# Expert products as three fp32r parts, with twelve row buffers and the first two pairs transposed inside the gather

**Trace summary.** One profiled execution on the slowest core, in us unless ns is written; L12 is line 12 of the kernel. 1 busy time (PEld: TensorE's weight loads), 2 busy tenths in 40 slices (PEclk: granted clock), 3 DMA queues, 4 the chain that ended last, 5 costly groups with the idle time before them and its releaser, 6 DMA issues.

```text
span 777.9 us, 16465 instructions
## 1 busy us (share of the span) xinstructions
PE 706.9 (91%) x5389; PEld 601.3 (77%) x5389; DVE 515.4 (66%) x1214; ACT 416.3 (54%) x962; POOL 409.4 (53%) x445
## 2 busy tenths in 40 slices
PE   5889898968999998999899899998998897999995
PEld 3566665657997998798787677887785675999994
DVE  5788868699549756986499642453799241656665
ACT  4678758648569547972045445442254445444431
POOL 3004777577788779500267777100277766244432
PEclk9999999989999999999789999999699999999998
DMA  9512654302322270000255666300078865799997
GB/s 288 203 41 76 185 170 143 109 15 102 106 76 76 87 221 8 2 2 3 64 155 172 191 205 208 97 0 0 22 229 251 275 204 170 240 293 288 318 307 222
DMA packets 96894, 113.24 MB, mean 146 GB/s; under 512 B 8908, under 2 KB 87352, under 8 KB 96568
## 3 DMA queue, kind: packets, MB, share of 16 engines
q1 hardware_dynamic: 83000, 74.43, 33.0%
q0 software_dynamic: 13824, 37.91, 13.4%
HBM read 59.71 MB, written 52.59 MB: 144 GB/s over the span
## 4 chain that ended last, share of the span: by engine, by line
PE 68%; DVE 11%; DMA 5%; ACT 4%; issue 4%; POOL 3%; SPq 3%; DVEq 0%; ACTq 0%; POOLq 0%
PE pYb L1758 11%; PE qb L1580 7%; PE bank L1691 5%; PE bank L1683 4%; PE pU L1818 3%; PE pP L1809 3%; PE pYb L1746 3%; PE bank L1678 3%; PE bank L1729 3%; PE pP L1783 2%; DVE Vr L1370 2%; POOL ys L868 2%; PE bank L1701 2%; PE tx L1571 2%; PE pPT L1849 2%
## 5 line engine op out<-in xcount | busy, mean ns | idle before, releaser
L868 POOL DMA_INDIRECT ys<-xs x144 | 150.5, 1045 | 80.9 <-ACT xs L916 48.6
L1758 PE MATMUL pYb<-we_sb,xsT 128*128 x576 | 147.6, 398 | 5.7 <-issue 3.6
L727 POOL DMA_INDIRECT rows<-ring,place x128 | 126.6, 989 | 43.7 <-issue 42.4
L1758 PEld LDWEIGHTS pYb<-we_sb,xsT 128*128 128x128 f32 x576 | 103.1, 195 | 31.8 <-issue 20.5
L916 ACT ACTIVATE xs<-pYb,xs 128x256 f32<-128x256 f32 x144 | 60.5, 471 | 87.2 <-PE pYb L1758 87.2
L1580 PE MATMUL qb<-wq,qx 128*128 128x392 f32 x256 | 91.3, 506 | 5.9 <-DVE qkv L1168 5.8
L1370 DVE SCALAR_TENSOR_TENSOR Vr<-bank,twoI 128x512 f16<-128x512 f32 x123 | 74.7, 679 | 12.3 <-PE bank L1678 12.3
L1580 PEld LDWEIGHTS qb<-wq,qx 128*128 128x128 f32 x256 | 48.0, 195 | 40.2 <-issue 9.0
L916 ACT ACTIVATE xsT<-pYb 128x512 f32<-128x512 f32 x72 | 43.0, 598 | 62.1 <-PE pYb L1746 62.0
L897 POOL TENSOR_TENSOR xin<-xin,yin 128x1024 f32<-128x1024 f32 x16 | 38.5, 2404 | 63.2 <-DMA xin<-in_x 57.9
L916 ACT ACTIVATE Xr<-bank 128x512 f16<-128x512 f32 x100 | 56.8, 611 | 13.8 <-PE bank L1691 11.4
(11 more groups left out here) (242 smaller groups left out, 1598.6 us busy)
## 6 DMA issues: line engine op xcount, KB each, us to landing
xs<-rows SPq DMA_DIRECT2D x144, 129.0 KB, 3.0
yin<-ys SPq DMA_DIRECT2D x32, 512.0 KB, 5.8
ring<-in_x SPq DMA_DIRECT2D x16, 512.0 KB, 8.7
xin<-in_x SPq DMA_DIRECT2D x16, 512.0 KB, 6.5
out<-obuf SPq DMA_DIRECT2D x16, 512.0 KB, 3.6
v_dram<-qkv SPq DMA_DIRECT2D x16, 256.0 KB
GR<-v_dram SPq DMA_DIRECT2D x16, 256.0 KB
ys<-xs POOLq DMA_INDIRECT x144, 3.3
```

The source lines that it names most:

```text
L727: gp.indirect_dma_start(rows[r], bass.IndirectOffsetOnAxis(ap=place[:, q, r, t:t + 1], axis=0), ring[q % 3][:, t, columns(r)], None).then_ ...
L868: gp.indirect_dma_start(ys[r], bass.IndirectOffsetOnAxis(ap=xs[slot][:, t, id_of(r)].bitcast(I32), axis=0), xs[slot][:, t, x_of(r)], None) ...
L1758: ins = mm(pYs[n % 2][:, t], xsT[n % 2][:, t, c], we_sb[:, c, bass.ds(at, D)], start=(c == 0), stop=(c == DC - 1))
```

**Starting point.**

- median of 3 runs: 779.95 us (777.84 to 780.94)
- profiled execution, its own time: 779.68 us
- profiled execution, span: 777.9 us
- busy: TensorE, its weight loads: 706.9 us, 601.3 us
- busy: VectorE, ScalarE, GpSimd: 515.4 us, 416.3 us, 409.4 us
- scatters of L868: 144, 150.5 us busy
- expert products of L1758: 576 instructions, 147.6 us busy

**Computes.**

```python
def step(carry, qkv):
    A, M = carry
    q, k, v = qkv
    u = k / (norm(k) + EPS)
    Au = A @ u
    denom = 1.0 + u @ Au
    A = A - outer(Au, Au) / denom
    z = Au / denom
    M = M + outer(v, sum(k * q) * z)
    return (A, M), M @ q
...
gate = softmax(xn @ Wg + bg)
topk_vals, topk_idx = top_k(gate, 2)          # then made to sum to one
y = einsum('bsi,eoi->bseo', xn, We) + be
ffn = einsum('bso...', y, gate_sparse)
return x + attn(xn) @ Wo.T + bo + ffn
```

**Modification.**

- Expert weights and transposed rows are each split into a high part in fp32r and a low part (the rest); the product is hi x hi + hi x lo + lo x hi, three fp32r matmuls in place of one fp32 matmul. The weights are split once, in eight pieces, by ScalarE and GpSimd before step 0; the rows for each pair, by a copy of ScalarE (high) and a subtraction of VectorE (low, `low_xs`).
- Most of the subtractions stand between the operations of the factor chain, spread by `chain_time`.
- 12 row buffers in place of 8; three buffers for transposed rows (two pairs ahead) in place of two.
- Step 0 does 40 pairs and step 1 does 32, in place of 36 each.
- The factors are transposed after the last pairs but three of a step, in place of after pair 23.
- The transposes of a step's first two pairs stand between the halves of the gather.
- Some small work is moved: clearing LT from GpSimd to VectorE, splitting gates and output weights to behind the updates, the first reloads of x to behind the last factor transposes, the loads of v to later pairs.

```diff
-    SLOTS = 8
+    SLOTS = 12
+    MAIN_SLOTS = 8
+    FIRST_PAIRS = 40
+    AHEAD = 2
+    WE_PIECES = 8
...
-    Y_AFTER = 23
-    V_AFTER = SLOTS + 2
+    LATE_PAIRS = 3
+    V_AFTER = SLOTS
...
+        def pairs_of(j):
+            return range(FIRST_PAIRS) if j == 0 else range(FIRST_PAIRS, RANKS * PAIRS)
...
+            sp.wait_ge(y_full, len(Y_PARTS) * NJ)
             for k in range(2):
                 load_x_again(k, k)
             for s in range(SLOTS):
-                sp.wait_ge(ys_sent[s], RANKS * PAIRS // SLOTS * 32)
-            sp.wait_ge(y_full, len(Y_PARTS) * NJ)
+                sp.wait_ge(ys_sent[s], uses(s) * 32)
...
+            for i in range(WE_PIECES):
+                pool.wait_ge(we_high, i + 1)
+                c, cols = we_piece(i)
+                gp.tensor_tensor(we_lo[:, c, cols], we_sb[:, c, cols], we_hi[:, c, cols].bitcast(F32), ALU.subtract)\
+                    .then_inc(we_split, 1)
...
             def keep_xs(n):
                 act.wait_ge(xsT_full, n + 1)
-                if n >= 2:
-                    act.wait_ge(ys_full, n - 1)
-                copy(xsT[n % 2][:], pXs[n % 2]).then_inc(xsT_kept, 1)
+                if n > AHEAD:
+                    act.wait_ge(ys_full, n - AHEAD)
+                copy(xs_hi[n % (AHEAD + 1)][:], pXs[n % (AHEAD + 1)]).then_inc(xs_high, 1)
...
+            def low_xs(n):
+                i = n % (AHEAD + 1)
+                dve.wait_ge(xs_high, n + 1)
+                split_low(xs_lo[i][:], pXs[i], xs_hi[i][:]).then_inc(xsT_kept, 1)
+
+            def chain_time(r):
+
+                return (r + 4) / sum(2 * (q + 4) for q in range(1, BLK))
...
+                pairs = pairs_of(j)
+                for n in pairs[0:AHEAD]:
+                    low_xs(n)
                 dve.wait_ge(blocks_gathered, 2 * j + 2)
...
+                early = len(pairs) - 1 - LATE_PAIRS
+                split, spent = AHEAD, 0.0
...
+                    spent += chain_time(r)
+                    while split < min(early, int(early * spent)):
+                        low_xs(pairs[split])
+                        split += 1
                     st.wait()
                     st.done(v.scalar_tensor_tensor(work[:, c + 1:BLK], prod[:, 0:r], RD[:, c:c + 1],
                                                    work[:, c + 1:BLK], ALU.mult, ALU.subtract, reverse1=True))
+                    spent += chain_time(r)
+                    while split < min(early, int(early * spent)):
+                        low_xs(pairs[split])
+                        split += 1
                     st.wait()
+                for n in pairs[split:early]:
+                    low_xs(n)
...
+                for n in pairs[early:early + AHEAD]:
+                    low_xs(n)
                 for part, (c0, c1) in enumerate(Y_PARTS):
...
+                    if part == 0:
+                        for n in pairs[early + AHEAD:]:
+                            low_xs(n)
...
                 if j == 0:
-                    split_gates()
-                    split_out_weights()
+                    dve.wait_ge(ys_full, FIRST_PAIRS)
+                    for par in range(2):
+                        v.memset(LT[par][:], 0.0).then_inc(lt_blank, 1)
                     dve.wait_ge(lt_blank, 2)
...
                     update(K - 1)
+                    split_gates()
+                    split_out_weights()
...
-                        ins = mm(pYs[n % 2][:, t], xsT[n % 2][:, t, c], we_sb[:, c, bass.ds(at, D)],
-                                 start=(c == 0), stop=(c == DC - 1))
+                        hi, lo = xs_hi[n % (AHEAD + 1)][:, t, c], xs_lo[n % (AHEAD + 1)][:, t, c]
+                        mm(pYs[n % 2][:, t], hi, we_hi[:, c, bass.ds(at, D)], start=(c == 0), stop=False)
+                        mm(pYs[n % 2][:, t], hi, we_lo[:, c, bass.ds(at, D)], start=False, stop=False)
+                        ins = mm(pYs[n % 2][:, t], lo, we_hi[:, c, bass.ds(at, D)], start=False, stop=(c == DC - 1))
...
                     if c % (BLK // 2) == BLK // 2 - 1:
                         ins.then_inc(blocks_gathered, 1)
+                    if c == BLK // 2 - 1:
+                        for n in pairs_of(j)[0:AHEAD]:
+                            xs_transpose(n)
...
-                xs_transpose(j * PAIRS)
-                for n in range(j * PAIRS, (j + 1) * PAIRS):
-                    if n + 1 < (j + 1) * PAIRS:
-                        xs_transpose(n + 1)
+                pairs = pairs_of(j)
+                for n in pairs:
+                    if n + AHEAD in pairs:
+                        xs_transpose(n + AHEAD)
                     experts(n)
-                    part = n - j * PAIRS - Y_AFTER
+                    part = n - pairs[-1] + LATE_PAIRS
                     if 0 <= part < len(Y_PARTS):
                         y_transpose(j, part)
```

More of the change, by code:

```diff
@@ L203, in build @@
     assert turns.index((NS - 1, 0, "AU", 0)) > TOTAL and CLEAR > TOTAL
+    WHOLE_DONE = max(i for i, (s, n, step, it) in enumerate(turns) if n == HALVES and step == "T" and it >= low_of(s, n))
+    assert WHOLE_DONE + WE_PIECES < len(turns)
     product_at, dve_at, act_at, pool_at = (Tally() for engine in range(4))
@@ L290, in build @@
             sb = sb_in(sm)
-            we_sb = sb("we_sb", [P, DC, E * D])
-            ring2 = sb("ring2", [P, QT_TILES, D + 4])
+            with ExitStack() as sw:
+                we_sb = sb_in(sw)("we_sb", [P, DC, E * D])
+            we_lo = sb("we_lo", [P, DC, E * D], F32R)
+            with ExitStack() as sw:
+                ring2 = sb_in(sw)("ring2", [P, QT_TILES, D + 4])
+            we_hi = sb("we_hi", [P, DC, E * D], F32R)
+            RD = sb("RD", [P, BLK])
+            sb("pad2", [P, BLK])
+            found = sb("found", [P, 2 * RANKS])
+            table = sb("table", [P, 2 * RANKS], I32)
+            with ExitStack() as sw:
+                xs = [sb_in(sw)(f"xs{i}", [P, 2, ROW]) for i in range(MAIN_SLOTS, SLOTS)]
             chosen = sb("chosen", [P, RANKS, NP, E], BF16)
@@ L310, in build @@
             skip = sb("skip", [P, RANKS, E])
-            found = sb("found", [P, 2 * RANKS])
-            table = sb("table", [P, 2 * RANKS], I32)
             twoI = sb("twoI", [P, P])
@@ L399, in build @@
                 work = sb("work", [P, BLK, BLK])
-                prod = sb("prod", [P, BLK, BLK])
-                below = sb("below", [P, BLK, BLK])
-                RD = sb("RD", [P, BLK])
+                prod = sb("prod", [P, BLK - 1, BLK])
+                below = sb("below", [P, BLK, BLK], BF16)
                 YTs = sb("YTs", [P, NP, BLK])
                 YT = [sb(f"YT{i}", [P, B, P]) for i in range(2)]
-                LT = [sb(f"LT{i}", [P, B, P]) for i in range(2)]
-                xs = [sb(f"xs{i}", [P, 2, ROW]) for i in range(SLOTS)]
-                xsT = [sb(f"xsT{i}", [P, 2, DC, P]) for i in range(2)]
+                with ExitStack() as sx:
+                    LT = [sb_in(sx)(f"LT{i}", [P, B, P]) for i in range(2)]
+                xs_hi = [sb(f"xs_hi{i}", [P, 2, DC, P], F32R) for i in range(AHEAD + 1)]
+                xs_lo = [sb(f"xs_lo{i}", [P, 2, DC, P], F32R) for i in range(AHEAD + 1)]
+                xs = [sb(f"xs{i}", [P, 2, ROW]) for i in range(MAIN_SLOTS)] + xs
             with ExitStack() as s3:
@@ L418, in build @@
                 pYa = ps_in(s3c)("pYa", [P, BLK // 2, P])
+                pXs.append(pYa[:, 12:16, :].rearrange("p (t c) m -> p t c m", c=DC))
         with ExitStack() as s4:
@@ L434, in build @@
             O_lo = sb("O_lo", [P, B, P], F32R)
-            xin = [sb(f"xin{i}", [P, B, D]) for i in range(2)]
             yin = [[sb(f"yin{r}_{i}", [P, B, D]) for i in range(2)] for r in range(RANKS)]
             obuf = [sb(f"obuf{i}", [P, B, D]) for i in range(2)]
+            xin = [sb(f"xin{i}", [P, B, D]) for i in range(2)]
             pWT = ps("pWT", [P, B, P])
@@ L486, in build @@
         xsT_full = sem("xsT_full")
+        xs_high = sem("xs_high")
         xsT_kept = sem("xsT_kept")
+        we_high = sem("we_high")
+        we_split = sem("we_split")
         ys_full = sem("ys_full")
@@ L575, in load_group, with uses, we_piece @@
                     (0, 2), (1, 2), (2, 4), (2, 4))[k]
+        def pairs_of(j):
+            return range(FIRST_PAIRS) if j == 0 else range(FIRST_PAIRS, RANKS * PAIRS)
+        def uses(s):
+            return len(range(s, RANKS * PAIRS, SLOTS))
+        def we_piece(i):
+            per = DC * E * D // WE_PIECES
+            return i * per // (E * D), slice(i * per % (E * D), i * per % (E * D) + per)
         def y_rows(j, h):
@@ L630, in _ @@
                     sp.dma_start(xs[slot][:, t], rows[r][bass.ds(at, P), :]).then_inc(xs_loaded[slot], 16)
-                k = n - PAIRS - V_AFTER
+                k = n - FIRST_PAIRS - V_AFTER
                 if k == 0:
@@ L876, in _ @@
                     gp.tensor_copy(YT[par][:], ident[:].unsqueeze(1).broadcast_to([P, B, P])).then_inc(yt_blank, 1)
```

(47 more changed lines are left out.)

**Predicted.** It took VectorE's factor chain with added subtractions and its tail, plus GpSimd's scatters in the second stretch, as bounds, the last stretch staying transfer-bound; 780 - 3 - 15 - 1 = 761 us, range 747 to 777.

**Effect.** The kernel now needs 1.2% more time.

The changed kernel takes 789.19 us (787.36 to 790.44, four runs) against 779.49 us before: 1.0117 times as long, 95% interval 1.0093 to 1.0142. It was forecast faster, at 761 us.

A forecast was written before the change was run, and what follows sets the result against it.

The forecast's parts named there:

- 1.3 us of TensorE for a pair's fp32r products: Both expert stretches: the three fp32r products would leave TensorE about 1.3 us a pair, against 1.73 us before.
- would end 3 us earlier with four more pairs: First expert stretch: it would end only about 3 us earlier, though it does 40 pairs.
- VectorE's chain with its subtractions, about 80 us: First stretch: 36 subtractions of 0.684 us add 25 us, making VectorE's factor chain about 80 us.
- a tail of 14 us: After VectorE's factor chain: the factor transposes with three late pairs follow, some 14 us.
- the forecast's own 2.54 us a pair: Both expert stretches: GpSimd's scatters for a pair of tiles take 2.54 us, one scatter issued every 1.27 us.
- some 15 us shorter with four pairs fewer: Second expert stretch, 32 pairs: the forecast's sum takes off 15 us.
- to end 18 us earlier: End of the second stretch: scatters should end about 18 us before those of the kernel before.
- 1.27 us each: Both expert stretches: GpSimd issues one scatter every 1.27 us, read from 653.03 to 654.30 us.
- The sum's last term, 1 us: Final 1 us taken off in the sum 780 - 3 - 15 - 1 = 761 us, with no place named.
- the 2 us that the transposes in the gather were to cost: Start of the factor chain: it gives back some 2 us to the transposes put into the gather.
- The rival named beforehand: Both stretches: TensorE, idle more often, gets its lower clock; about 800 us. Slower by over 0.5% was given 0.10.

**Why the prediction was wrong.**

The main cause of the slower kernel: three fp32r products in place of one fp32 product are short enough to lay bare the register load that TensorE's sequencer makes for each tile's expert offset, and a pair came to cost TensorE 2.6 us in place of the 2.17 us of fp32. With fp32 products put back into the changed kernel it took 774.96 us against 789.19 us, and with the register loads taken out (the expert's columns fixed) 778.34 us. What kept even that from being faster than the kernel before is the pace of the scatters, which the forecast left out of the first stretch. There are two failed steps, then: a load put at nothing, and scatters put at nothing in one of the two stretches and sized too low in the other.

- The products themselves were sized about right. The forecast was 1.3 us of TensorE for a pair's fp32r products; they add 12 x 0.117 = 1.40 us, and with the transposes a pair takes 1.85 us once the loads are gone. The first step that failed is that nothing was added for the load. The trace of before has it, 144 times, but as a wait of TensorE's products it showed only as 3.6 us in all (list by line, and waits from 386 to 662 us):

```profile
L1756 PEldq TENSOR_LOAD <-table x144: 297/308/757, 387.9 to 650.0; - x144
```

```profile
PE pYb L1758 <- issue: 3.6, 15, 0.7
```

- The trace of after has 0.31 us for the load itself and about 0.75 us from its start to the tile's first weight load, of which a gap of up to 0.25 us and a first product of 0.36 to 0.38 us in place of 0.12 us stay visible: 2.62 - 1.85 = 0.77 us a pair. The Trainium skill (DMA: Bandwidth & Descriptors, under Latency and other measured facts) gives a floor of about 600 ns for a `tensor_load`. The trace has 308 ns as the median of the 144 loads alone, so the measurement is lower; with the register operations behind it, the cost is higher.
- The forecast that the first stretch (from the first gather to the panels, TensorE's work behind the last pair of step 0) would end 3 us earlier with four more pairs came from VectorE's chain with its subtractions, about 80 us, and a tail of 14 us as the limit. GpSimd does not stand in that sum, though at the forecast's own 2.54 us a pair its 40 pairs are 102 us. This is the second step that failed. The panels started 124.0 us after the first gather in place of 108.7 us; with the loads taken out 116.8 us; and only with the loads and half of the scatters taken out 107.5 us, near the 105.7 us of the forecast, and the kernel took 767.2 us. Taken out in this order, the loads are worth 7.2 us in this stretch and the scatters 9.3 us; in the other order the scatters are worth 2.0 us and the loads 14.5 us. VectorE waited 22.7 us for rows in the changed kernel; its added 0.69 us a pair was not the limit there.
- The second stretch (from the panels to the last stretch) was to be some 15 us shorter with four pairs fewer. It was 7.4 us shorter, and with the loads taken out 14.3 us (154.0 in place of 168.3 us; 153.7 us with half of the scatters taken out too), so there the loads are what was missing in the sum. The scatters, which were to end 18 us earlier, ended 4.5 us later, and with the loads taken out only 3.3 us earlier (653.5 against 656.8 us).
- The scatters were sized too low: 1.27 us each is the spacing of two neighbours in one chain. With the loads taken out, where they set the pace, the 80 scatters of the first stretch start from 394.7 to 503.0 us, 1.37 us apart. They are what stops the gain at 778.3 us. But alone they did not make the changed kernel slow: with half of them left out it still took 787.1 us. Whether it is GpSimd's issuing or the transfers of the scatters beside the loads of rows that slows the freeing of buffers was not separated.
- The sum's last term, 1 us, is worked out nowhere in the forecast, and the 2 us that the transposes in the gather were to cost do not appear in it; both are small beside the miss of 28 us.
- The rival named beforehand, a lower granted clock of TensorE in both stretches, did not occur: the profile grants 0.94 from 390 to 440 us and 1.00 from 440 to 487 us, then 0.97 from 570 to 620 us and 1.00 from 620 to 648 us. In the kernel before it grants 0.92 and 1.00 in the first stretch (386 to 440, 440 to 485 us).
- The split gather neither helps nor hurts here: with the gather put back in one piece the kernel took 788.1 us.

What stays open: the loads were not new. The same edit gives 6.2 us in the kernel before, so of the 10.9 us that it gives in the changed kernel 4.6 us are what the change laid bare on top, and with the loads out of both kernels the changed one is still 5.0 us slower. What those 5.0 us are was not shown. fp32 products in the changed kernel were not run with the columns fixed, so the 14.2 us of the fp32r parts are not divided any further. From the gather to the last stretch the changed kernel gains 14.1 us without the loads and 13.7 us with fp32 products, so over the expert stretches nothing shows that would have to be put down to the subtractions, as long as loads or scatters set the pace; with both reduced they do hold TensorE, for 9.6 us. The 4.6 us that the other parts of the change gain together with fp32 products were not divided either.

**What to carry to other kernels.**

Before making TensorE's instructions shorter, count what its sequencer does between them: a register load for each tile was hidden here only by the work already queued ahead of it, and shortening that work brought it out. Write down a time for every engine in every stretch, too, and take the longest: the 40 pairs of scatters, 102 us, were missing from the first one. An engine that issues without a gap need not be the limit: GpSimd looked saturated in the changed kernel, and halving its work gained 2 us, until the other limit at nearly the same pace was gone too. Where two limits lie so close together, take away each alone and both together (10.9, 2.1 and 22.0 us here) before naming one.

**What the runs showed of the hardware.**

- A register load begins while products queued ahead of it still run (at 428.3 us, with three products still to start), and the tile's products behind it start only after its register operations, here 0.75 us later.
- Behind such a load the first product of a tile adds 0.36 to 0.38 us to TensorE's chain, even at 430.49 us, where no gap is shown, and the following ones 0.12 us, so the load costs more than it shows as idle time. In the kernel before, register loads showed as 3.6 us of waits and their removal saved 6.2 us.
- An fp32r product of 128 x 128 with 256 columns adds 0.117 us, an fp32 one (two instructions) 0.43 us, by 1.73 us for a pair's four, both at a granted clock of 1.00 of full speed.
- TensorE was granted 1.00 of its clock from 376 to 378 us, when the changed kernel's first gather with its short matmuls began, and 0.50 (the 1.2 GHz level) from 380 to 395 us, through the rest of the gather, its wait of 1.2 us and the first pair. That pair's products, from 391.6 to 393.7 us, started 0.21 us apart in place of 0.12 us. TensorE was busy all the time from 392 us, and from 397 us it was granted 1.00 again.
- The same indirect scatter is 1.27 us from its neighbour where nothing holds it (653.03 to 654.30 us in the kernel before) and 1.37 us on average over the 80 of a stretch in which it sets the pace.
